# Edges of a feed-forward part: order of a rsqrt and a weight load, banks split between two engines, last steps bank by bank

**Profiler page.** How to read it: one execution, slowest core, us unless ns; L and a number is a source line. 1 busy time by engine, 2 the same in 40 slices (tenths; PEclk the granted TensorE clock), 3 DMA queues, 4 the chain that set the end, 5 groups by cost and what they waited for, 6 DMA issues and landing times.

```text
span 952.5 us, 17717 instructions; the slowest of 8 cores (944.9 to 952.5 us)
## 1 busy us (share of the span) xinstructions
PE 807.0 (85%) x5846; PEld 550.5 (58%) x5936; DVE 539.8 (57%) x1332; ACT 307.7 (32%) x663; POOL 272.1 (29%) x339
## 2 busy tenths in 40 slices
PE   0033655989999999999978999999999999999996
PEld 0032424556767575767546666666666666666663
DVE  0710237879779746575634564745647465574655
ACT  0010222334463515353413333243423434333221
POOL 1774221132232303335820040502305031050510
PEclk9999979899999989999998999999999999999998
DMA  8609965445353102527994010100001000010001
GB/s 205 220 1 155 176 134 138 135 126 178 78 146 111 24 1 36 99 45 110 166 173 85 1 45 2 45 2 14 32 2 45 2 23 24 1 45 1 34 13 44
DMA packets 29320, 69.47 MB, mean 73 GB/s; under 512 B 4144, under 2 KB 4272, under 8 KB 28208
## 3 DMA queue, kind: packets, MB, share of 16 engines
q0 software_dynamic: 16128, 29.37, 19.7%
q1 hardware_dynamic: 13104, 38.98, 12.7%
HBM read 89.30 MB, written 8.39 MB: 103 GB/s over the span
## 4 chain that ended last, share of the span: by engine, by line
PE 76%; DMA 8%; DVE 6%; POOL 5%; issue 3%; ACT 1%; SPq 1%; DVEq 0%; POOLq 0%; ACTq 0%
PE dense L637 23%; PE ret L656 11%; PE score L656 11%; PE dense L442 10%; PE dense L429 9%; PE dense L455 6%; DMA wg_bf<-L_attn_W_G 3%; DMA wk_bf<-L_attn_Wk 2%; DMA gkcol_sb<-gkcol 2%; PE trb L467 1%; DVE osb L1064 1%; POOL qp_t L268 1%; DVE retn L936 1%; PE ret L500 1%; PE ret L504 1%
## 5 line engine op out<-in xcount | busy, mean ns | idle before, releaser
L637 PE MATMUL dense<-h,w1q 128*128 128x256 bf16 x2048 | 265.9, 273 | 7.6 <-DVE tb L1045 7.6
L637 PEld LDWEIGHTS dense<-h,w1q 128*128 128x128 bf16 x2048 | 200.1, 98 | 81.8 <-issue 8.1
L796 ACT ACTIVATE sinb<-dense,betac 128x256 bf16<-128x256 f32 x256 | 121.6, 475 | 305.6 <-PE dense L637 297.3
L1045 DVE SCALAR_TENSOR_TENSOR tb<-sinb,acol,dense 128x256 f32<-128x256 bf16 x256 | 122.0, 476 | 168.6 <-ACT sinb L796 168.5
L656 PE MATMUL score<-w2q,actb 128*128 128x512 bf16 x477 | 146.1, 379 | 10.2 <-DVE osb L1064 6.3
L656 PE MATMUL ret<-w2q,actb 128*128 128x512 bf16 x489 | 147.7, 380 | 1.2
L1051 DVE TENSOR_SCALAR actb<-tb,b1c 128x256 bf16<-128x256 f32 x256 | 111.1, 434 | 28.2 <-DVE tb L1045 0.9
L409 POOL TENSOR_TENSOR osb<-osb,gbb 128x512 f32<-128x512 f32 x28 | 35.5, 1267 | 308.4 <-DVE osb L1064 306.3
L656 PEld LDWEIGHTS ret<-w2q,actb 128*128 128x128 bf16 x512 | 50.2, 98 | 59.4 <-issue 0.6
L429 PE MATMUL dense<-h,wq_bf 128*128 128x256 bf16 x512 | 60.9, 281 | 18.9 <-DMA wq_bf<-L_attn_Wq 18.3
L442 PE MATMUL dense<-wg_bf,h 128*128 128x512 bf16 x248 | 62.0, 390 | 11.9 <-DMA wg_bf<-L_attn_W_G 11.5
(11 more groups left out here) (114 smaller groups left out, 904.4 us busy)
## 6 DMA issues: line engine op xcount, KB each, us to landing
ring<-L_wmod SPq DMA_DIRECT2D x32, 512.0 KB, 5.4
wms<-L_wmod SPq DMA_DIRECT2D x8, 1024.0 KB, 7.3
w1q<-L_ffn_W POOLq DMA_DIRECT2D x32, 256.0 KB, 10.5
w2q<-L_ffn_W POOLq DMA_DIRECT2D x32, 256.0 KB, 18.3
OUT<-osb SPq DMA_DIRECT2D x32, 256.0 KB, 2.0
xbf<-L_attn_X POOLq DMA_DIRECT2D x16, 256.0 KB, 5.9
ring<-L_attn_W_O SPq DMA_DIRECT2D x8, 512.0 KB, 4.5
wq_bf<-L_attn_Wq POOLq DMA_DIRECT2D x8, 256.0 KB, 10.4
```

Of the source, the lines that this page charges most:

```text
L637: mm = e.matmul(b[:, 0:256], w1q[f // 8][:, dk * 1024 + (f % 8) * 128: dk * 1024 + (f % 8 + 1) * 128], h2[tau % 2][:, dk * 256:(dk + 1) * ...
L796: e.activation(sinb[:, (n % 4) * 256:(n % 4 + 1) * 256], bank("t", n)[:, 0:256], AF.Sin, bias=betac[:, f:f + 1], scale=0.1).then_inc(*m.up ...
L1045: e.scalar_tensor_tensor(t_, sinb[:, (n % 4) * 256:(n % 4 + 1) * 256], acol[:, f:f + 1], bank("t", n)[:, 0:256], ALU.mult, ALU.add).then_i ...
```

**Timings so far.**

| what | us |
|---|---|
| time, median of 3 runs (lowest to highest) | 952.93 (952.24 to 955.46) |
| the profiled execution: its own time / span of its slowest core | 954.01 / 952.5 |
| spans of the eight cores | 944.9 to 952.5 |
| busy PE / DVE / ACT / POOL | 807.0 / 539.8 / 307.7 / 272.1 |
| idle time of PE ahead of the W1 matmuls (L637), released by DVE | 7.6 |
| idle time of PE ahead of the W2 matmuls (L656, `score` banks), released by DVE's scaling (L1064) | 6.3 |
| w1q pieces from 440 to 530 us, issue to landing: min / median / max | 7.0 / 11.5 / 18.8 |

**Computes.**

```python
mod = (_silu(L0_c) @ L0_wmod).reshape(8, 6, 1, -1)
sa, ca, ga, sb, cb, gb = (mod[:, i] for i in range(6))
ga = (2 * (ga >= 0) - 1) * jnp.maximum(jnp.abs(ga), 0.25)      # gb likewise
h = _layernorm(x) * (1 + ca) + sa
x = x + ga * attn(h)          # retention with group norm, gated by silu(X @ W_G), then @ W_O
h = _layernorm(x) * (1 + cb) + sb
hidden = jnp.einsum('bsd,df->bsf', h, W1) + b1
q = hidden + 0.1 * w_imag * jnp.sin(theta + hidden * 0.1) * (jnp.cos(theta) * w_real + jnp.sin(theta) * w_imag)
x = x + gb * (jnp.einsum('bsf,fd->bsd', relu(q), W2) + b2)
```

**Change tried.** Four things. POOL forms the rsqrt of layer norm group 1 before it waits for `wo(15, 1)` and issues the last quarter of W1. DVE applies the last group norm before feed-forward step 0 instead of before step 1. At the edges of groups 0 to 6 DVE scales banks 0 and 2, and ACT copies banks 1 and 3 (before: DVE 0 and 1, ACT 2 and 3). For the last group, TensorE takes the last three W2 steps bank by bank instead of step by step and signals each bank, DVE scales each bank as it comes, and the residual of bank 1 is added by POOL instead of DVE.

```diff
@@ -241,7 +241,10 @@
             for tau in range(NG):
                 for j in range(4):
                     i, hf = 2 * tau + j // 2, j % 2
-                    e.wait_ge(*m.at("out_ready" if tau + 1 < NG else "out_last", (tau, j)))
+                    if tau + 1 < NG or j == 1:
+                        e.wait_ge(*m.at("out_ready", (tau, j)))
+                    else:
+                        e.wait_ge(*m.at("out_last", j))
                     e.dma_start(out_h[i * 128:(i + 1) * 128, hf * 512:(hf + 1) * 512],
                                 osb[:, j * 512:(j + 1) * 512]
                                 ).then_inc(*m.up(f"store{j}", tau, 16))
@@ -387,11 +390,12 @@
             gate(15)
             e.wait_ge(*m.at("ret_mm", (15, 1)))
             w2_load(3, range(8))
-            e.wait_ge(*m.at("wo_mm", (15, 1)))
-            w1_load(3, range(8))
             for tau in range(NG):
                 if tau + 1 < NG:
                     ln_rstd("ln2", tau + 1)
+                    if tau == 0:
+                        e.wait_ge(*m.at("wo_mm", (15, 1)))
+                        w1_load(3, range(8))
                 else:
                     for j in range(4):
                         i, hf = 2 * tau + j // 2, j % 2
@@ -399,12 +403,16 @@
                                         xbf[:, i * 1024 + hf * 512:i * 1024 + (hf + 1) * 512],
                                         gbb2[:, hf * 512:(hf + 1) * 512], ALU.add
                                         ).then_inc(*m.up("xb", j))
+                    e.wait_ge(*m.at("xb", 1))
+                    e.wait_ge(*m.at("o_scaled", (tau, 1)))
+                    e.tensor_tensor(osb[:, 512:1024], osb[:, 512:1024], xb[:, 512:1024], ALU.add
+                                    ).then_inc(*m.up("out_ready", (tau, 1)))
                     continue
                 for j in range(4):
                     i, hf = 2 * tau + j // 2, j % 2
                     o = osb[:, j * 512:(j + 1) * 512]
-                    e.wait_ge(*m.at("o_scaled" if j < 2 else "o_copied", (tau, j)))
-                    if j >= 2:
+                    e.wait_ge(*m.at("o_scaled" if j % 2 == 0 else "o_copied", (tau, j)))
+                    if j % 2:
                         step(e.tensor_mul(o, o, gab[:, hf * 512:(hf + 1) * 512]), ("om", tau, j))
                     step(e.tensor_tensor(o, o, gbb2[:, hf * 512:(hf + 1) * 512], ALU.add),
                          ("ob", tau, j))
@@ -613,7 +621,15 @@
                     elif g >= 1:
                         wo(c0 - 2 + (s - 16) // 2, s % 2)
 
-            for n in range(NSTEP + LAG):
+            def ffn2(k, j):
+                f, t, hf = k % NF, j // 2, j % 2
+                return e.matmul(acc[j][:, :],
+                                actb[:, (k % 4) * 256 + t * 128:(k % 4) * 256 + (t + 1) * 128],
+                                w2q[f // 8][:, (f % 8) * 1024 + hf * 512:
+                                            (f % 8) * 1024 + (hf + 1) * 512],
+                                start=(f == 0), stop=(f == NF - 1))
+
+            for n in range(NSTEP):
                 tau, f = n // NF, n % NF
                 if n < NSTEP:
                     if n == 5:
@@ -640,25 +656,27 @@
                                       h2[tau % 2][:, dk * 256:(dk + 1) * 256],
                                       start=(dk == 0), stop=(dk == 7))
                     mm.then_inc(*m.up("ffn1", n))
-                if n >= LAG:
+                if LAG <= n < NSTEP:
                     k = n - LAG
                     tau, f = k // NF, k % NF
                     if tau == 0 and f % 8 == 0:
                         e.wait_ge(*m.at(f"w2q{f // 8}_in"))
                     e.wait_ge(*m.at("act", k))
                     for j in range(4):
-                        t, hf = j // 2, j % 2
                         if f == 0:
                             if tau == 0:
-                                e.wait_ge(*m.at("retn", (15, hf)))
+                                e.wait_ge(*m.at("retn", (15, j % 2)))
                             else:
-                                e.wait_ge(*m.at("o_scaled" if j < 2 else "o_copied", (tau - 1, j)))
-                        mm = e.matmul(acc[j][:, :],
-                                      actb[:, (k % 4) * 256 + t * 128:(k % 4) * 256 + (t + 1) * 128],
-                                      w2q[f // 8][:, (f % 8) * 1024 + hf * 512:
-                                                  (f % 8) * 1024 + (hf + 1) * 512],
-                                      start=(f == 0), stop=(f == NF - 1))
+                                e.wait_ge(*m.at("o_scaled" if j % 2 == 0 else "o_copied",
+                                                (tau - 1, j)))
+                        mm = ffn2(k, j)
                     mm.then_inc(*m.up("ffn2", k))
+            for j in range(4):
+                for k in range(NSTEP - LAG, NSTEP):
+                    if j == 0:
+                        e.wait_ge(*m.at("act", k))
+                    mm = ffn2(k, j)
+                mm.then_inc(*m.up("ffn2_last", j))
 
 
         def scalar_program(e):
@@ -798,7 +816,7 @@
                 if n >= LAG + NF - 1 and (n - LAG) % NF == NF - 1 and n - LAG < NSTEP - 1:
                     tau = (n - LAG) // NF
                     e.wait_ge(*m.at("ffn2", n - LAG))
-                    for j in (2, 3):
+                    for j in (1, 3):
                         if tau >= 1:
                             e.wait_ge(*m.at(f"store{j}", tau - 1))
                         e.activation(osb[:, j * 512:(j + 1) * 512], acc[j][:, :], AF.Copy
@@ -1023,10 +1041,28 @@
                             mm = e.tensor_mul(gbb2[:, r], gbb2[:, r], gab[:, r])
                         mm.then_inc(*m.up("misc_done"))
 
+            def scale_out(tau, j):
+                if tau >= 1:
+                    e.wait_ge(*m.at(f"store{j}", tau - 1))
+                e.tensor_mul(osb[:, j * 512:(j + 1) * 512], acc[j][:, :],
+                             gab[:, (j % 2) * 512:(j % 2 + 1) * 512]
+                             ).then_inc(*m.up("o_scaled", (tau, j)))
+
+            def finish_last(tau):
+                for j in range(4):
+                    o = osb[:, j * 512:(j + 1) * 512]
+                    e.wait_ge(*m.at("ffn2_last", j))
+                    scale_out(tau, j)
+                    if j == 1:
+                        continue
+                    e.wait_ge(*m.at("o_scaled", (tau, j)))
+                    e.wait_ge(*m.at("xb", j))
+                    e.tensor_add(o, o, xb[:, j * 512:(j + 1) * 512]).then_inc(*m.up("out_last", j))
+
             for n in range(NSTEP + LAG):
                 tau, f = n // NF, n % NF
                 if n < NSTEP:
-                    if n == 1:
+                    if n == 0:
                         gn_apply(15)
                     if n in WO7_STEP:
                         x2_evac(14 + WO7_STEP[n] // 2, WO7_STEP[n] % 2)
@@ -1052,22 +1088,14 @@
                                     ALU.add, ALU.max).then_inc(*m.up("act", n))
                 if n >= LAG + NF - 1 and (n - LAG) % NF == NF - 1:
                     tau = (n - LAG) // NF
-                    last = tau == NG - 1
-                    e.wait_ge(*m.at("ffn2", n - LAG))
                     if tau == 0:
                         e.wait_ge(*m.at("wo_mm", (15, 1)))
-                    for j in range(4 if last else 2):
-                        hf = j % 2
-                        o = osb[:, j * 512:(j + 1) * 512]
-                        if tau >= 1:
-                            e.wait_ge(*m.at(f"store{j}", tau - 1))
-                        e.tensor_mul(o, acc[j][:, :], gab[:, hf * 512:(hf + 1) * 512]
-                                     ).then_inc(*m.up("o_scaled", (tau, j)))
-                        if last:
-                            e.wait_ge(*m.at("o_scaled", (tau, j)))
-                            e.wait_ge(*m.at("xb", j))
-                            e.tensor_add(o, o, xb[:, j * 512:(j + 1) * 512]
-                                         ).then_inc(*m.up("out_last", (tau, j)))
+                    if tau == NG - 1:
+                        finish_last(tau)
+                        continue
+                    e.wait_ge(*m.at("ffn2", n - LAG))
+                    for j in (0, 2):
+                        scale_out(tau, j)
 
         with nc.Block("main") as blk:
             blk.sync(sync_program)
```

**Effect.** Change in run time: -0.77%.

The change took the kernel from 953.30 us to 946.35 us (medians of five runs each, taken in turn); the ratio is 0.9923, 95% interval 0.9896 to 0.9949. That is faster by 0.8%, but 7 us where 13.6 were forecast, and outside the forecast range of 936.0 to 944.0 us. One of the five runs of the kernel before, 970.71 us, was a slow one (in some executions the cores of one die show a lower granted clock and take longer); the ratio, and the medians and ratios under Experiments, leave such runs out. The profiled execution took 946.35 us, its slowest core spans 944.8 us.

What follows compares the result with a forecast made beforehand. TensorE was taken to bound the kernel wherever the change acts, so its idle time there counts. The terms 7.6 + 2 + 0.5 + 1.5 + 2 = 13.6 us saved gave 939.3 us, range 936.0 to 944.0.

Steps and rivals of the forecast that it cites:

- Rsqrt before the weight load: Early feed-forward, POOL: rsqrt ahead of the last W1 load removes TensorE's 7.62 us wait and an estimated 2 us slow restart.
- The load is in time: Last W1 load, issued at the same moment: last piece lands near 511 us, step 24 asks near 514; no new wait.
- Group norm one step earlier: Before feed-forward step 0: shortens a 1.95 us wait, but first activation stands behind 2.6 us of DVE; about 0.5 us net.
- Edges: At each of seven group edges the second bank's 0.22 us wait goes, the first one's stays; 1.5 us gained.
- The end: Last group's banks: first starts 1.3 us sooner, one addition to POOL gains 0.6, TensorE waits 0.65; 2 us net gain.

**Why the prediction fell short.**

The kernel got faster because TensorE no longer stands for 7.6 us near 495 us, and it gained only 7 us, not 13.6, because the change put an addition on POOL into the last 11 us of the program: POOL's drain, the entry that closes its queue ahead of the block's last barrier, ends 9.2 us after POOL's last operation, and in these traces the barrier did not open before it. With that addition put back on DVE and everything else kept, the kernel took 940.75 us instead of 946.35, inside the forecast range; with a fill of 8 columns on POOL put there in its place it took 945.34.

- *Rsqrt before the weight load: 7.6 us of stall and about 2 us of slow restart.* Right in mechanism and size. With only the rsqrt moved, the stretch from the first W1 matmul to the first edge shortened by 9.98 us, which leaves 2.4 for the restart, and the kernel took 944.20 us against 953.47. The granted clock was 0.85 in the stall and 0.57 in the 5.3 us after it; in the changed kernel it is 1.00 in that stretch.
- *The load is in time, near 511 us for step 24 near 514.* Almost. Nothing moved in the load's start, but the margin was thinner than read: in the changed kernel pieces of W1 landed up to 19.4 us after their issue on the slowest core (18.8 before), and four of eight cores waited, 0.7 us on the slowest core and 2.6 at most.
- *Group norm one step earlier: 0.5 us.* Not found. Less the wait for the load, the changed kernel took 69.94 - 0.74 = 69.20 us from the first W1 matmul to the first edge, the kernel with the rsqrt part alone 69.22. The cores without a wait for the load show no gain either: 69.03 to 69.04 us in the changed kernel, 66.82 to 69.23 with the rsqrt part alone. A wait of TensorE for the group norm (1.6 us there) became one for the first activation (1.3 us) and a short one behind it.
- *Edges: 0.22 us each, 1.5 us in all.* Right: the distance of two edges fell from 57.69 to 57.48 us (read from the traces; this part was not run alone).
- *The end: 2 us net, of which 0.6 from an addition on POOL.* This is the step that failed. As its terms stand (1.3 us sooner, 0.6 from POOL, less 0.65 of waiting) they give 1.25 us, not 2; the error that counts is another. The work of the end did get shorter, by 1.6 us (from the last edge to the last addition 57.95 us with this part alone, 59.58 before), though POOL's addition stretched a concurrent addition on DVE from 0.69 to 1.19 us and so gave more than half of its own gain (0.86 us for one pair less on DVE) back: with all additions on DVE the last one ended only 0.4 us later. The GPSIMD Engine Reference of the Trainium skill (section Key points) says that POOL shares its SBUF interfaces with VectorE and contends with VectorE instructions that have two SBUF inputs. The trace agrees: DVE's addition has two such inputs, and it took 1.19 us beside POOL's addition and 0.69 us without it. What the sum left out is the program's close. It counted the path to the last addition and took what follows as unchanged; but the block ended only when every engine had drained, and by moving POOL's last operation from 909 us to 935 us the change moved POOL's drain from 918 us, where it was free, to 944.6, about 5 us behind the last store. By itself the end is therefore a loss in the trace: with this part alone, 3.4 us more from the last edge to the end of the span than before.

The sum as it came, by the traces of the slowest cores: the first W1 matmul 0.4 us earlier (not of the change's making), 9.3 at the start (10.0 less 0.7 of waiting for the load), 0.21 at each of six distances between edges (1.3), 1.8 from the last edge to the last addition (its own 0.2 and 1.6 of the end): 12.75 us together, the 950.10 - 937.35 us by which the last addition came earlier. Of that 5 us went into the wait for POOL's drain, which leaves the 7.7 us by which the span shortened. The reading that failed could have been made beforehand: the trace before has POOL's drain of 14.96 us, ending 9.2 us after POOL's last operation.

What stays open is what POOL does in these 9.2 us. They were the same after four additions of 1.2 us, after one, and after a fill of 8 columns; whether they hang on the loads that POOL issued earlier was not tried, nor whether a wait late in POOL's program costs them without an operation behind it.

**What to carry to other kernels.**

Before giving an engine a late piece of work, look at what that engine does at the program's close: here the end was set by the last engine to drain, not by the last store, and POOL's drain had been hidden because POOL was done some 40 us earlier. A span that ends well after the last landing is read from the queue entries of the block's end, and the wait's named releaser there may be the wrong engine; look for the drain that ends last. And a short operation that others wait for belongs ahead of a long wait in the same engine's program: the moved rsqrt was worth about 10 us here in the trace, and all the rest of the change together cost time.

**What the hardware showed unexpectedly.**

POOL's drain at the block's end lasted 9.18 to 9.29 us beyond POOL's last operation on all eight cores of all six kernels, whatever the operation, while in the same place SyncE's took 7 ns, ACT's 0.49 us, DVE's 0.70 us and TensorE's 1.7 to 2.3 us. The page VectorE: DVE Perf Modes of the Trainium skill (section The DRAIN you can't avoid) tells of two kinds of drain: a flush after each VectorE operation, and drains of a constant 12 ns or so on all five engines, from what the runtime puts ahead of and behind a program. SyncE's 7 ns here are near the latter and the other four are far longer; they carry a line of this kernel, and whether they are of that kind no run here shows.
